# Keys and queries: fp32 transposes by feature and DMA stacking in place of bf16 part transposes by head

## The edit

Before, parts were made first and transposed after. Now fp32 keys and queries are transposed by feature (four 128x128 transposes for a batch), split into parts in that form (`kT`, `qT`), and each part is put into its place in `kst` or `qst` by a DMA from SBUF to SBUF of 128 KB, six for each batch and tensor. So that a DMA's rows are contiguous, ACT writes the features in the order (half, dimension, head), and the heads stand in `kst` and `qst` in another order, which `values` and `out_finish` follow. The remainders of keys and queries share a buffer `rest` with two slots. Subtractions of the remainders go from POOL to DVE, and those of the keys' low part from DVE to POOL; the casts of middle parts are on ACT. The six casts of the whole context at the start become eight permuting copies. `quant_m` has four slots instead of eight.

```diff
-        parts = sbuf("parts", [P, T * H * KS], BF16)
...
+        kT = prob[:].rearrange("p a s -> p (a s)").bitcast(BF16).rearrange("p (n b s) -> p n b s", n=3, b=B)
+        kst = sbuf("kst", [P, B, H, S], BF16)
...
+        rest = sbuf("rest", [P, 2, C * S])
...
+PART_ROWS = ((0, 1, 2), (3, 4), (5,))
+KEY_ROWS = ((0, 3, 5), (1, 4), (2,))
+STACKED = 6 * 16
... sync
+            def stack_rows(to, part, place, landed):
+                sp.dma_start(to[HD * place:HD * (place + 1)].rearrange("d (j c) s -> d j (c s)", c=C), part).then_inc(landed, 16)
...
+            for b in range(B):
+                for n, done in enumerate((kh_done, km_done, kl_done)):
+                    sp.wait_ge(done, b + 1)
+                    for place in KEY_ROWS[n]:
+                        stack_rows(kst[:, b], kT[:, n, b, :], place, keys_stacked[b])
...
+            def stack_queries(b):
+                for n, done in enumerate((qh_done, qm_done, ql_done)):
+                    sp.wait_ge(done, b + 1)
+                    if b == 2:
+                        sp.wait_ge(w3_ps, B)
+                    if b >= 3:
+                        sp.wait_ge(score_ps, H * (b - 2))
+                    for place in PART_ROWS[n]:
+                        stack_rows(qst[b % 3], qT[:, b % 2, n, :], place, queries_stacked[b])
+            stack_queries(0)
             sp.wait_ge(W1_high, 1)
             sp.wait_ge(W1_low, 1)
             sp.dma_start(raw_w, W2T.rearrange("p m n -> p (m n)")).then_inc(in_W2, 16)
+            stack_queries(1)
... (stack_queries(2) and (3) follow neg_max_rows(0) and (1))
... gpsimd
-            key_rest(0)
-            key_rest(1)
...
+            def key_low(b):
+                pool.wait_ge(km_done, b + 1)
+                nc.gpsimd.tensor_tensor(kT[:, 2, b, :], rest[:, b % 2, :], kT[:, 1, b, :], ALU.subtract).then_inc(kl_done, 1)
... scalar
-            for n in range(2):
-                v = slice(half * n, half * (n + 1))
-                for k in (5, 3, 0):
-                    last = nc.scalar.copy(kv[:, v, k, :], heads(cx[:])[:, v])
-                last.then_inc(kh_done, 1)
+            def permute_ctx(b):
                 act.wait_ge(in_ctx[b], 16)
+                for t in range(TB * b, TB * (b + 1)):
+                    last = nc.scalar.copy(dims_first(cxp[:, t, :]), natural(cx[:, t, :]))
+                last.then_inc(cxp_done, 1)
...
             for b in range(1, B):
                 ln_apply(x1, 1, b).then_inc(y_done, 1)
+                key_high(b - 1)
                 yT_copy(b)
+            key_high(B - 1)
+            for b in range(B):
+                key_middle(b)
...
+            query_high(0)
+            query_middle(0)
             query_norm(2)
+            query_high(1)
+            query_middle(1)
             query_norm(3)
... vector
+            def key_rest(b):
+                dve.wait_ge(kh_done, b + 1)
+                if b >= 2:
+                    dve.wait_ge(kl_done, b - 1)
+                nc.vector.tensor_tensor(rest[:, b % 2, :], PS[:, key_bank(b), :], kT[:, 0, b, :], ALU.subtract).then_inc(krest_done, 1)
+            for b in range(B):
+                key_rest(b)
             dve.wait_ge(route_ps, 1)
... (after the last residual of the expert stage)
+            query_rest(0)
+            query_rest(1)
... tensor
-                for h in range(8):
-                    last = nc.tensor.transpose(PSB[0:KS, key_bank(i), P * h:P * (h + 1)], krow[:, t, 8 * half + h, :], ident_b[:])
+                for c in range(C):
+                    for t in range(TB):
+                        last = nc.tensor.transpose(PS[:, key_bank(b), S * c + P * t:S * c + P * (t + 1)], cxp[:, TB * b + t, P * c:P * (c + 1)], ident[:])
...
+            pe.wait_ge(up_done, K0 * B)
+            query_transposes(0)
             mix(B - 1)
+            query_transposes(1)
... row_scores
-                pe.wait_ge(qst_done, 4 * b + (2 if i < 4 else 3 if i < 8 else 4))
+                if i == 0:
+                    pe.wait_ge(keys_stacked[b], STACKED)
+                    pe.wait_ge(queries_stacked[b], STACKED)
```

More of the change, by code:

```diff
@@ L245, in heads, with key_bank, query_bank, head_in @@
             return a.rearrange("p t (h d) -> p (t h) d", h=H)
[L247 to L252, removed]
+        def key_bank(b):
+            return 2 + b
+        def query_bank(b):
+            return (0, 6, 5, 6)[b]
+        def head_in(slot):
+            return HC * (slot % C) + slot // C
+        def natural(a):
+            return a.rearrange("p (c j d) -> p c j d", c=C, j=HC)
+        def dims_first(a):
+            return a.rearrange("p (c d j) -> p c j d", c=C, j=HC)
         def max_bank(b):
@@ L327, in _ @@
                     neg_max_rows(s)
+                if s in (0, 1):
+                    stack_queries(s + 2)
                 if s >= 3:
@@ L459, in _ @@
                 for i in range(STEPS):
-                    if s == 1 and i == 10:
-                        query_rest(3)
+                    if s == 1 and i == SPLIT2 + 2:
+                        query_low(2)
                     if 1 <= s <= B and 0 <= output_step(s, i) < H:
@@ L520, in yT_copy, with key_high, key_middle @@
                 nc.scalar.copy(yT[:, :, S * b:S * (b + 1)], PS[:, 6 + b % 2, :].rearrange("p (c s) -> p c s", c=C)).then_inc(yT_done, 1)
[L522 to L526, removed]
+            def key_high(b):
+                act.wait_ge(kT_ps, b + 1)
+                nc.scalar.copy(kT[:, 0, b, :], PS[:, key_bank(b), :]).then_inc(kh_done, 1)
+            def key_middle(b):
+                act.wait_ge(krest_done, b + 1)
+                nc.scalar.copy(kT[:, 1, b, :], rest[:, b % 2, :]).then_inc(km_done, 1)
             scale(0)
@@ L559, in query_norm @@
             def query_norm(b):
-                ln_apply(x2, 2, b).then_inc(q_done, 1)
+                act.wait_ge(rstd_done[2], b + 1)
+                for t in range(TB * b, TB * (b + 1)):
+                    last = nc.scalar.activation(dims_first(xn[:, t, :]), natural(x2[:, t, :]), ACT.Identity, bias=shift[:, 2, t:t + 1],
+                                                scale=rstd[:, 2, t:t + 1])
+                last.then_inc(q_done, 1)
             def query_high(b):
-                act.wait_ge(q_done, b + 1)
+                act.wait_ge(qT_ps, b + 1)
                 if b >= 2:
[L565 to L568, removed]
+                    act.wait_ge(queries_stacked[b - 2], STACKED)
+                nc.scalar.copy(qT[:, b % 2, 0, :], PS[:, query_bank(b), :]).then_inc(qh_done, 1)
             def query_middle(b):
                 act.wait_ge(qrest_done, b + 1)
[L572 to L584, removed]
+                nc.scalar.copy(qT[:, b % 2, 1, :], rest[:, b % 2, :]).then_inc(qm_done, 1)
             expert_gelu(0)
@@ L612, in _ @@
                 for i in range(STEPS):
[L613 to L616, removed]
+                    if s == 1 and i == SPLIT2:
+                        query_high(2)
+                    if s == 1 and i == SPLIT2 + 1:
+                        query_middle(2)
                     if 1 <= s <= B and 0 <= output_step(s, i) < H:
@@ L619, in _ @@
                         act.wait_ge(score_ps, u + 1)
+                        if u == 0:
+                            for b in range(B):
+                                act.wait_ge(keys_stacked[b], STACKED)
                         if u >= NPROB:
@@ L625, in _ @@
                 if s == 1:
+                    query_high(3)
                     query_middle(3)
-                    for i in range(4):
-                        query_copy(3, i)
                 for m in range(M1):
@@ L750, in _ @@
                 first_residual(b)
-            dve.wait_ge(km_done, 1)
-            kv = kpart.rearrange("p t h k d -> p (t h) k d")
-            nc.vector.tensor_tensor(kv[:, :, 2, :], heads(krest), kv[:, :, 1, :], ALU.subtract).then_inc(kl_done, 1)
-            def key_copy(i):
-                t, half = divmod(i, 2)
-                dve.wait_ge(kT_ps, i + 1)
-                nc.vector.tensor_copy(kst[0:KS, 8 * half:8 * half + 8, P * t:P * (t + 1)],
-                                      PSB[0:KS, key_bank(i), :].rearrange("k (h s) -> k h s", h=8)).then_inc(kst_done_v, 1)
-            for i in range(KEYS_ACT.start):
-                key_copy(i)
+            def key_rest(b):
+                dve.wait_ge(kh_done, b + 1)
+                if b >= 2:
+                    dve.wait_ge(kl_done, b - 1)
+                nc.vector.tensor_tensor(rest[:, b % 2, :], PS[:, key_bank(b), :], kT[:, 0, b, :], ALU.subtract).then_inc(krest_done, 1)
+            for b in range(B):
+                key_rest(b)
             dve.wait_ge(route_ps, 1)
@@ L820, in _, with query_rest @@
             dve.wait_ge(expert_bd2, 1)
-            for i in range(KEYS_ACT.stop, 14):
-                key_copy(i)
-            def query_middle(b):
-                dve.wait_ge(qrest_done, b + 1)
-                v = qpart[:, b % 2].rearrange("p t h k d -> p (t h) k d")
```

(61 more changed lines are left out.)

145 lines of the change are left out of this document (47 added, 98 removed).

## The program it belongs to

```python
x = x + tanh(g_xattn[0]) * fp8_product(layernorm(x), ctx, mask)
x = x + tanh(g_ffn[0]) * experts(layernorm(x), ...)      # top 2 of 8, then @ w3.T + b3
# q = layernorm(x), k = v = ctx, 16 heads of 16 features, in chunks of 128 keys:
scores = einsum('bhqd,bhkd->bhqk', q, kj) * 16 ** -0.5
out = softmax(where(causal, -inf, scores)) @ vj
x = x + tanh(g_xattn[1]) * out
x = x + tanh(g_ffn[1]) * blocks(layernorm(x), ...)       # top 4 of 16, W1, gelu, W2
```

## Baseline

| | |
|---|---|
| median of 3 runs | 252.93 us |
| profiled execution | its span 254.3 us, its time 254.0 us |
| PE busy | 182.8 us (72%) |
| DVE busy | 159.3 us (63%) |
| ACT busy | 121.1 us (48%) |
| POOL busy | 120.2 us (47%) |
| share of the chain that ended last | PE 53%, DVE 20%, ACT 8%, issue 6%, DMA 6%, POOL 5% |

### Profiler output for the unedited kernel

How to read it: one execution, slowest core, us unless ns; L and a number is a source line. 1 busy time by engine, 2 the same in 40 slices (tenths; PEclk the granted TensorE clock), 3 DMA queues, 4 the chain that set the end, 5 groups by cost and what they waited for, 6 DMA issues and landing times.

```text
span 254.3 us, 4468 instructions
## 1 busy us (share of the span) xinstructions
PE 182.8 (72%) x1625; PEld 144.1 (57%) x1625; DVE 159.3 (63%) x423; ACT 121.1 (48%) x191; POOL 120.2 (47%) x171
## 2 busy tenths in 40 slices
PE   0000002447989989598797789998999899999995
PEld 0000001326878868466555565677867677779784
DVE  5968999993484554887861877574844443455211
ACT  0039323654556258585975854127353655330120
POOL 8225987859504245416453252256334744360332
PEclk9999999999979999887997997999999999999999
DMA  6970040000000400000000000000010000000001
GB/s 213 346 253 1 0 165 0 0 0 0 5 0 4 166 0 1 3 0 4 3 4 3 0 3 4 3 1 1 3 37 11 0 23 0 23 1 21 23 0 41
DMA packets 5669, 8.68 MB, mean 34 GB/s; under 512 B 1617, under 2 KB 5009, under 8 KB 5265
## 3 DMA queue, kind: packets, MB, share of 16 engines
q1 hardware_dynamic: 4352, 6.83, 7.8%
q10 hardware_dynamic: 1088, 1.05, 1.2%
q0 software_dynamic: 208, 0.53, 0.9%
HBM read 7.26 MB, written 1.05 MB: 33 GB/s over the span
## 4 chain that ended last, share of the span: by engine, by line
PE 53%; DVE 20%; ACT 8%; issue 6%; DMA 6%; POOL 5%; ACTq 1%; POOLq 0%; DVEq 0%
PE PS L1278 11%; PE PS L1285 7%; DMA cx<-in_ctx 6%; PE PS L1217 4%; PE PS L1060 4%; PE PS L1105 3%; PE PS L1184 3%; DVE negm L866 3%; PE PS L1115 3%; PE PS L1144 3%; PE PS L1273 3%; PE PS L1181 3%; PE PS L1203 2%; PE PS L1125 2%; ACT parts L622 2%
## 5 line engine op out<-in xcount | busy, mean ns | idle before, releaser
L478 POOL TENSOR_TENSOR g_l<-cx,g_h 128x256 fp32r<-128x256 f32 x32 | 23.3, 732 | 36.2 <-DVE g_h L958 36.2
L622 ACT ACTIVATE parts<-PS 128x384 f32<-128x384 f32 x64 | 30.0, 492 | 20.2 <-PE PS L1204 18.5
L345 POOL TENSOR_SCALAR_AFFINE_SELECT parts<-parts 128x256 f32<-128x256 f32 x64 | 25.4, 407 | 29.0 <-ACT parts L622 28.8
L866 DVE TENSOR_REDUCE negm<-PS 128x2 f32<-128x512 f32 (+1 forms) x48 | 32.0, 687 | 10.4 <-PE PS L1184 9.8
L635 ACT ACTIVATE cx<-PS 128x256 f32<-128x256 f32 x32 | 12.3, 383 | 42.7 <-PE PS L1278 35.6
L958 DVE CAST g_h<-cx 128x256 fp32r<-128x256 f32 x32 | 9.4, 294 | 25.4 <-ACT cx L635 25.4
L370 POOL TENSOR_TENSOR rstd<-vare,half_neg 128x2 f32<-128x2 f32 x12 | 10.7, 896 | 24.0 <-DVE vare L656 24.0
L1285 PE MATMUL PS<-W_h,g_h 128*128 128x256 f32 x64 | 21.1, 330 | 1.2 <-ACT cx L635 1.1
L1278 PE MATMUL PS<-wT_h,W_h 128*128 128x256 f32 x64 | 21.4, 335 | 0.0
L1009 PE MATMUL PS<-ident_b,vaug 128*128 128x128 bf16 x16 | 2.4, 307 | 25.5 <-DVE vaug L734 25.5
L1181 PE MATMUL PS<-caus_b,ident_b 128*128 128x256 bf16 (+1 forms) x48 | 16.3, 339 | 5.9 <-DVE negm L866 5.4
(11 more groups left out here) (197 smaller groups left out, 536.4 us busy)
## 6 DMA issues: line engine op xcount, KB each, us to landing
swT_s<-in_swT SPq DMA_DIRECT2D x1, 2048.0 KB, 14.4
x<-in_W1T SPq DMA_DIRECT2D x1, 1024.0 KB, 4.7
x<-in_W2T SPq DMA_DIRECT2D x1, 1024.0 KB, 5.1
out<-x SPq DMA_DIRECT2D x8, 128.0 KB, 1.7
x<-in_x ACTq DMA_DIRECT2D x2, 256.0 KB, 4.6
x<-in_x SPq DMA_DIRECT2D x2, 256.0 KB, 4.2
cx<-in_ctx SPq DMA_DIRECT2D x2, 256.0 KB, 7.3
cx<-in_ctx ACTq DMA_DIRECT2D x2, 256.0 KB, 10.8
```

Of the source, the lines that this page charges most:

```text
L345: return nc.gpsimd.affine_select(out=ap, in_=ap, pattern=pattern, base=base, channel_multiplier=mul, compare_op=op, fill=fill)
L478: nc.gpsimd.tensor_tensor(g_l[:, m, :], gT[:, n % 2, :], g_h[:, m, :].bitcast(F32), ALU.subtract).then_inc(g_low, 1)
L622: nc.scalar.activation(prob[:, u % NPROB, :], PS[:, 3 + u % 2, 0:S + P], ACT.Exp, scale=ATT_SCALE).then_inc(exp_done, 1)
L866: nc.vector.tensor_reduce(to, PS[:, n % 2, :].rearrange("p (h k) -> p h k", k=keys), AX.X, ALU.max, negate=True).then_inc(max_done, 1)
```

## A guess before measuring

No one engine bounds roughly 18 to 145 us; a chain over ACT, DVE and TensorE does, mostly TensorE from 58 us. 252.9 - 2.5 - 12.5 - 2.5 + 2.5 + 5 = 242.9 us; likeliest 243, 8 in 10 between 237 and 250.

## On the chip

Run time went up by 2.4%.

The changed kernel takes 258.32 us (four runs, 257.77 to 260.1) against 253.47 us for the kernel before on the same chip: a ratio of 1.024, 95% interval 1.0197 to 1.0283, so it is slower, by 2.0 to 2.8%. The forecast was 243.

What follows compares the result with a forecast made beforehand.

Steps and rivals of the forecast that it cites:

- The context's casts: Context stage: ACT's six casts last until 24.02 us, the next stage's scale is ready at 21.12; replacing them gains 2.5 us.
- The transposes off TensorE: 55 to 146 us: stacked transposes hold 9.1 (keys) and 6.9 us (queries) of the chain; net gain about 12.5 us.
- ACT's copies: ACT's copies of the queries, 1.01 us each, go along with the stacked transposes: gain 2.5 us.
- What comes back at the router: Two-slot remainder buffer ties the keys' second half to POOL's and ACT's steps ahead of the router: costs about 2.5 us.
- The tail of the first queries: Behind the last residual: DVE subtraction, cast, POOL subtraction, DMA before row scores; about 4.5 us, taken as 5 with semaphores.
- The strongest way to the other side: 48 stacking DMAs in one queue, each holding it 1.8 us, delay row scores past 106: about 257 us; slower given 0.08.

Runs made afterwards that it cites:

- the run in which the first queries were not waited for: Changed kernel, but for batches 0 to 2 the DMAs put the keys' parts into the queries' place, so no row score waits for the queries' split: 258.88 us, ratio 1.0178.

## Afterwards

### Why the prediction was wrong

**The main cause.** The change made the kernel slower, 258.3 us against 253.5, though it takes 256 bf16 transposes off TensorE and puts only 32 fp32 ones there (per batch of queries four in 0.6 us where 32 had taken 1.95). It turned the preparation of the queries into a chain over five in-order engines and queues (TensorE's transpose, ACT's cast, DVE's subtraction, ACT's cast, POOL's subtraction, the DMA), and placed it behind the last residual of the expert stage, in front of the row maxima. DVE was through with that residual 6.8 us sooner than before, and the first row maximum came at 105.4 us instead of 104.4. POOL's bias additions, which now meet the router, and TensorE's lower clock behind its new gaps took more. With the same data, the same DMAs and their waits, but the first queries split before the last residuals, DVE's subtraction for batch 1 moved behind the first maxima, POOL held back until the router was done and TensorE kept busy, the kernel took 249.2 us: 9.1 us less than the change as it was made, 1.2% (0.7 to 1.7) less than the kernel before. POOL and the busy TensorE without the order took 253.5 us (with 97 added matmuls, where the kernel of 249.2 us has 71); so on top of these two the order carries 4.3 of the 9.1 us (4.0 by the ratios to the kernel before), and the two give 4.8 together. One at a time each gave less (POOL 2.4, the busy TensorE 0.8, the first queries alone 1.0), none of it clear of noise; in the traces the next wait takes most of it.

**The context's casts, forecast 2.5 us** because they end 2.9 us behind the scale that the next stage needs. The side was right by luck, the way was wrong. DVE's statistics of the last batch ended at 51.1 us instead of 55.9, 4.8 us sooner, but the scale itself came later (25.3 us, it had been ready at 21.1). POOL's first additions, set free by the shorter ACT work, now ran beside DVE's normalization (two operations in 2.39 us where they had taken 0.73) and not beside the rounding, whose operations became shorter (one of 128x512 in 0.69 us where it had taken 1.75). First the kernel before, then the changed one:

```profile
18.19 0.73 DVE L666 TENSOR_SCALAR xn<-x,mv,rstd 128x256 f32<-128x256 f32 x2
27.82 6.05 POOL L393 TENSOR_TENSOR xb<-x,kst 128x512 f32<-128x512 f32 x4
29.33 1.75 DVE L732 TENSOR_TENSOR xn<-xn,kst 128x512 f32<-128x512 f32 x1
...
17.80 2.39 DVE L677 TENSOR_SCALAR xn<-x,mv,rstd 128x256 f32<-128x256 f32 x2
18.78 5.21 POOL L423 TENSOR_TENSOR xb<-x,yT 128x512 f32<-128x512 f32 x4
27.73 0.69 DVE L745 TENSOR_TENSOR xn<-xn,scratch 128x512 f32<-128x512 f32 x1
```

Two traces show this; no run isolated it.

**The transposes off TensorE, forecast 12.5 us, and 2.5 for ACT's copies.** This is the step that failed. It took the share of the chain of waits that a removed operation holds (10.0% and 7.6% of 91 us) for time that its removal gives. For the keys most of it came. Behind the 4.8 us of the context stage, the router's sums start 6.6 us sooner (61.0 us, before 67.6), which adds 1.8, and from the first expert product to the end of the last statistics the kernel takes 27.3 us where it took 30.3, which adds 3.0. Not all of these 1.8 and 3.0 us belong to the keys' transposes: in the kernel before a POOL step of the last normalization, on the chain ahead of the router, took 2.67 us beside a long DVE subtraction of the keys' split, and takes 0.69 us now, and 32 of the queries' transposes (1.95 us) stood in the second stretch. For the queries the forecast did not hold. Slot 0 is paced by DVE, 12 maxima of 0.69 us: they lasted 8.6 us against 9.5. Slot 1 got 3 us longer (33.3 us from the last maximum of slot 0 to the first of slot 2, before 30.2) although TensorE's work between 116.6 and 144.4 us fell from 22.3 to 17.5 us. As the traces read, the transposes had stood in the chain there because they were what TensorE did while others set the pace. ACT's copies went as forecast, but its casts and the DMAs took their place in the chain.

**What comes back at the router, forecast 2.5 us through the two-slot buffer of remainders, which ties the keys' split to the router.** The amount was fair (the router's sums to the first expert product took 9.5 us, before 6.8), but by luck, as the cause was not the buffer. The buffer cost 0.3 us (the router's products end at 60.4 us, DVE begins on them at 60.8); 3.5 us were POOL's memset and four additions: with these held back until the router was done, the stretch from DVE's first operation of the router to the first expert product took 6.0 us instead of 9.5.

**The tail of the first queries, forecast 5 us** from the last residual to the row scores, which were to begin near 100 us, before at 104.43. That last figure was misread: at 104.43 us DVE takes its first maximum, the row scores had begun at 101.67 us. The tail measured 6.65 us to the first row score and 7.8 to the first maximum, and the row scores began at 104.25 us. The mis-sized term is the DMA: 3.9 us from issue to landing for 128 KB onto 16 partitions, taken as 1.8 from a copy of 8 KB. And the tail was counted once; the same split for batch 1 stood in front of the maxima too (at 103.4 us in the run in which the first queries were not waited for), and the stacking of batch 2 stopped slot 1 for 3.3 us.

**TensorE's clock** was not in the sum at all. The engine idled for 8.3 us ahead of the row scores and more in slot 1, and behind the gaps the clock fell from the full level (2.4 GHz) to the lower one (1.2 GHz): the granted clock was 0.50 from 126 to 130 us, around the end of the wait of 3.3 us, and 0.76 on average from 92 to 104 us. The mean was 0.932, in most runs of the kernel before 0.97 to 0.99. Restored alone (0.979, by 109 added matmuls) it was worth 0.8 us; the first 16 expert products took 3.96 us then, and 5.73 without. The Trainium skill, "TensorE: Matmul & The Clock Gate", section "What's actually happening", says that the clock follows how busy the array has been; the trace agrees.

**The strongest way to the other side** named the DMAs' hold on one queue and 257 us. The time was near by luck, the mechanism was not: the 24 stackings of keys issue at 0.6 us each, the last at 74.2 us, and the slowest DMA of the stacking landed after 13.4 us, long before the row scores at 104 us; and 56 copies of 128 KB added to the kernel before, 48 of them of the form of the stacking, cost nothing clear of noise (ratio 1.0041, 0.9988 to 1.0095).

**Left open:** how the 4.8 us of POOL and clock divide, since the clock's worth depends on which waits are left; what the order gives without the other two, which no run took alone; what the early 4.8 us owe to which of POOL's moves; and the 6 us between the 249.2 us reached and the 243 of the forecast.

### What to carry to other kernels

The share of the chain that an operation holds is not what its removal gives: look at what the engine would have waited for in its place, and price the new path step by step over all engines, each step behind what stands in front of it in that engine's order. Work that replaces a transpose by a split and a DMA must start as soon as its data is there, not where the transpose stood. A stage that comes earlier meets new neighbours, here POOL's additions.

### What the runs showed of the hardware

- DMAs of 128 KB inside SBUF with 16 destination partitions and rows of 1 KB moved 126 GB/s with the queue full (78 to 82 us of the kernel before with added copies), in the changed kernel 116 to 119 (slices 10 to 12). Copies of the same size onto 128 partitions, with a load from memory in the same queue, came to 361 GB/s together (90 to 92 us); their own share is not separated. The Trainium skill, "SBUF — State Buffer", section "Door 1: The DMA port swizzle", says that the bandwidth depends on how many of 16 ports the partitions reach, and its formula puts 16 neighbouring partitions on 4 of them. The section has about 109 GB/s as the most for partitions 0 to 15; the 116 to 126 GB/s measured here are near that and above it, with several DMAs in the queue that went to different blocks of 16. No run tried one block alone or another set of partitions.
- Added TensorE work, 109 matmuls, raised its mean clock from 0.932 to 0.979 and made the kernel no slower.
- A DVE cast of 128x32 took 0.85 us beside a POOL memset and 0.18 with POOL's work moved away; two normalizations of 128x256 took 2.39 us beside POOL's work and 0.73 in the kernel before, where POOL did nothing then. A POOL operation of 128x2 took 2.67 us beside a DVE subtraction of 128x2048, and 0.70 in the median.
